# Cross attention rotated by elements, whole-tile scores, a quadrant mask and shifted stage borders

### What does this kernel compute?

```python
x = x + cross(layernorm(x), ctx)            # 16 heads of 8, rotary on q and k, softmax over 128 keys
y = layernorm(x)
for l in range(2):                          # the ffn block, two layers
    h = shift_token(y)                      # second half of the features comes from the token before
    q, k, v = split(h @ wqkv[l])            # 8 heads of 64
    q, k = l2norm(q) * qs[l], l2norm(k) * ks[l]
    q, k = rotary_xpos(q, k)
    p = softmax(8 * q @ k.T + band)         # keys of the own window of 64 tokens and the one before it
    y = y + (p @ v) @ wo[l]
    h = layernorm(shift_token(y)) * g + b
    a, u = split(h @ w1[l] + b1[l])
    y = y + (a * gelu(u)) @ w2[l] + b2[l]
out = x + y

def rotary_cross(q):                        # head of 8, cos and sin tables of 4 frequencies, repeated
    return q * cos + concat(-q[4:8], q[0:4]) * sin
```

### What does the change do?

In the cross attention, q and k are projected plainly and once more with the halves of each head swapped: two matmuls of 128 columns instead of four. A row tile of 32 partitions now holds four whole heads. VectorE makes the rotated q with two multiplies and an add of 128 columns; GpSimd makes the rotated k with a multiply of 256, an add of 128, and a multiply of 512 that writes four copies, each with three of its four heads zeroed by a 0/1 table. A row tile's scores are then one matmul of 512 columns; the transposed scores stay four of 128. The order of TensorE's and VectorE's tasks in a step changes. The band mask of the local attention, one product with the identity over the full array for each of two banks, becomes two products of 64 rows and 64 output rows for each bank. The second layer's local attention starts a step earlier, the last pair of a feed-forward part uses another PSUM bank, the first rotation of the first layer is put later in VectorE's order, some waits at the borders move, and ScalarE calls each function once on a spare column ahead of its stage.

```diff
         F_AT.append(at + NS + F_AFTER_L)
-        at = F_AT[-1] + NP + 1
+        at = F_AT[-1] + NP
     END = F_AT[-1] + NP + F_DOWN
     PREP_W1 = [PREP_X + 4] + [a + PREP_UP for a in L_AT[1:]]
...
         x_stat, x_mv, x_ve, x_rstd, x_norm = (signal(n) for n in ("x_stat", "x_mv", "x_ve", "x_rstd", "x_norm"))
-        x_tr, x_qp, x_kp, x_q, x_k = (signal(n) for n in ("x_tr", "x_qp", "x_kp", "x_q", "x_k"))
-        x_ht, x_kr = signal("x_ht", 2), signal("x_kr", SLABS)
+        x_tr, x_qp, x_kp = (signal(n) for n in ("x_tr", "x_qp", "x_kp"))
+        x_q, x_k = signal("x_q", 3), signal("x_k", 3)
+        x_ht, x_kr = signal("x_ht", 2), signal("x_kr", 2)
         x_vp, x_v, x_bo = signal("x_vp"), signal("x_v"), signal("x_bo")
         x_s, x_max, x_st, x_exp = (signal(n, 2) for n in ("x_s", "x_max", "x_st", "x_exp"))
...
         def ht_bank(g):
-            return LB_QK if g < 2 else LB_HT
+            return BIN if g < 3 else LB_HT
+
+        def down_bank(p):
+            return FB_UP[3] if p == NP - 1 else FB_DOWN
 
...
-                def score(s, j, n):
+                def score(s, j):
                     b, r = s % QKB, slice(ROWS * j, ROWS * (j + 1))
-                    return eng.matmul(ps[:, j, n * 128:(n + 1) * 128], qT[r, b, n, :], kT[r, b, n, :],
+                    return eng.matmul(ps[:, j, :], qT[r, b, :], kT[r, b, :, :].rearrange("p n t -> p (n t)"),
                                       start=True, stop=True)
 
                 def minus_max(u, j):
@@ -369,7 +372,7 @@
 
                 def score_T(u, j, n):
                     b, r = u % QKB, slice(ROWS * j, ROWS * (j + 1))
-                    return eng.matmul(ps[:, j, n * 128:(n + 1) * 128], kT[r, b, n, :], qT[r, b, n, :],
+                    return eng.matmul(ps[:, j, n * 128:(n + 1) * 128], kT[r, b, n, :], qT[r, b, :],
                                       start=False, stop=True, skip_group_check=True)
...
+                    if active(X_S):
+                        for j in mine:
+                            a = score(s, j)
                     for n in range(SLABS):
-                        if active(X_S):
-                            for j in mine:
-                                a = score(s, j, n)
                         if active(X_ST):
                             for j in theirs:
                                 z = score_T(u, j, n)
...
-                    for n in range(SLABS):
-                        mm = eng.matmul(ps[:, bank, n * 128:(n + 1) * 128], wqx[:, i, n, :], hT[:, s % HTB, i, :],
+                    for a in range(2):
+                        mm = eng.matmul(ps[:, bank, a * 128:(a + 1) * 128], wqx[:, i, a, :], hT[:, s % HTB, i, :],
                                         start=True, stop=True)
                     mm.then_inc(done.sem, 1)
...
+                    if t > L_AT[0]:
+                        eng.wait_ge(l_htc.sem, after(l_htc, t - L_AT[0] - 1))
...
@@ -472,20 +479,20 @@
                     scores(0)
                 if active(X_QK):
                     project(1, BK, x_kp, x_kr)
+                if active(X_OUT):
+                    project_out()
+                if active(X_QK):
+                    project(0, BQ, x_qp, x_q)
                 if active(X_TOP):
                     maxima_T()
                 if active(X_ST):
                     project_v()
-                if active(X_OUT):
-                    project_out()
                 if active(X_S) or active(X_ST):
                     scores(1)
-                if active(X_QK):
-                    project(0, BQ, x_qp, x_q)
+                if active(X_PV):
+                    weigh()
                 if active(X_IN):
                     tokens_T()
-                if active(X_PV):
-                    weigh()
...
                     eng.wait_ge(l_htc.sem, after(l_htc, g - 1))
                     eng.wait_ge(y_attn.sem, after(y_attn, g - L_OUT - 1))
-                    if layer == 0 and s == 0:
-                        eng.wait_ge(x_q.sem, after(x_q, NS - 1))
-                    if layer == 0 and s == 2:
+                    if g < 3:
+                        clock = L_AT[0] + t
+                        eng.wait_ge(x_v.sem, after(x_v, min(clock - X_ST, NS - 1)))
+                        eng.wait_ge(x_topc.sem, after(x_topc, min(clock - X_TOP, NS - 1)))
+                    if g == 3:
                         eng.wait_ge(x_exp.sem, after(x_exp, NS - 1, 1))
                     eng.transpose(ps[:, ht_bank(g), 0:128], y_all[:, s, :], ident[:, :]).then_inc(l_ht.sem, 1)
...
                     if s == 0:
                         eng.wait_ge(w_split, (layer + 1) * 2)
                         if layer == 0:
-                            eng.wait_ge(l_htc.sem, after(l_htc, 1))
                             eng.wait_ge(x_q.sem, after(x_q, NS - 1))
...
-                    if s == 0:
-                        if layer == 0:
-                            eng.wait_ge(x_exp.sem, after(x_exp, NS - 1))
-                        else:
-                            eng.wait_ge(y_in.sem, after(y_in, g + NS - 1))
+                    if s == 0 and layer == 0:
+                        eng.wait_ge(x_exp.sem, after(x_exp, NS - 1))
+                    if s == 0 and layer > 0:
+                        eng.wait_ge(y_in.sem, after(y_in, layer * NS + NS - 3))
                     project(ps[:, LB_V, :], s % VB, 2).then_inc(l_vp.sem, 1)
...
                     for c in range(2):
-                        eng.matmul(ps[:, LB_S + c, :], identb[:, :], bandm[:, :], start=True, stop=True)
+                        r = slice(DL * c, DL * (c + 1))
+                        for half in range(2):
+                            eng.matmul(ps[64 * half:64 * (half + 1), LB_S + c, :], identb[r, r], bandm[r, half, :],
+                                       start=True, stop=True)
                     for h in range(HL):
...
+                    if layer > 0 and s == 0:
+                        eng.wait_ge(y_in.sem, after(y_in, layer * NS + NS - 1))
...
@@ -703,7 +715,7 @@
                     for i in range(2):
                         for j in range(NJ):
                             k = rows(j) + (j == NJ - 1)
-                            mm = eng.matmul(ps[:, FB_DOWN, i * 128:(i + 1) * 128],
+                            mm = eng.matmul(ps[:, down_bank(p), i * 128:(i + 1) * 128],
                                             hid[0:k, g % 2, j, i * 128:(i + 1) * 128], w2[0:k, j, :],
...
                     eng.wait_ge(x_k.sem, after(x_k, s - 2))
-                    for n in range(SLABS):
-                        eng.activation(kraw[:, s % 2, n, :], ps[:, BK, n * 128:(n + 1) * 128], ACT.Identity,
-                                       bias=kbias[:, n:n + 1]).then_inc(x_kr.sem, 1)
+                    for a in range(2):
+                        eng.activation(kraw[:, s % 2, a, :], ps[:, BK, a * 128:(a + 1) * 128], ACT.Identity,
+                                       bias=kbias[:, a:a + 1]).then_inc(x_kr.sem, 1)
...
                 if active(L_SCORE):
                     exps()
+                if t - L_SCORE == NS - 1:
+                    eng.activation(spare[:, :], onecol[:, :], ACT.Gelu)
                 if active(L_ROT):
...
                 if active(F_UP):
                     gates(2)
+                if t - F_UP == NP - 1 and layer < LAYERS - 1:
+                    eng.activation(spare[:, :], onecol[:, :], ACT.Exp)
                 if active(F_NORM):
...
@@ -996,19 +1013,14 @@
             eng.tensor_scalar(wx_in[:, 0, :], wx_in[:, 0, :], wqsum[:, 0:1], None, ALU.add).then_inc(setup_q, 1)
             def spread_weights():
                 eng.wait_ge(setup_e, 1)
-                for i, (src, dst) in enumerate(Q_FROM + K_FROM):
-                    half = src * FREQS
-                    eng.tensor_copy(
-                        wqx[:, int(i >= len(Q_FROM)), :, :].rearrange("p n (j f c) -> p (n j) f c", j=TILES, c=COMBOS)[:, :, :, dst],
-                        bc(wx[:, int(i >= len(Q_FROM)), :].rearrange("p (h d) -> p h d", d=DX)[:, :, half:half + FREQS].unsqueeze(3),
-                           [128, HX, FREQS, len(range(*dst.indices(COMBOS)))])).then_inc(setup_w, 1)
+                for dst, src in ((wqx[:, 0, :, :], wx[:, 0, :]), (wqx[:, 1, :, :], wx[:, 1, :]), (perm[:, :, :], ident[:, :])):
+                    heads = src.rearrange("p (n j d) -> p j n d", j=TILES, d=DX)
+                    plain = dst[:, 0, :].rearrange("p (j n d) -> p j n d", n=SLABS, d=DX)
+                    swapped = dst[:, 1, :].rearrange("p (j n d) -> p j n d", n=SLABS, d=DX)
+                    eng.tensor_copy(plain, heads).then_inc(setup_w, 1)
+                    eng.tensor_copy(swapped[:, :, :, 0:HALFX], heads[:, :, :, HALFX:DX]).then_inc(setup_w, 1)
+                    eng.tensor_copy(swapped[:, :, :, HALFX:DX], heads[:, :, :, 0:HALFX]).then_inc(setup_w, 1)
                 eng.wait_ge(const_in, 16 * N_CONST)
-                for c, dst in K_FROM:
-                    half = c * FREQS
```

(106 more changed lines are left out.)

### What does the profiler show before the change?

The page is one execution under the profiler, slowest core; times in us unless marked ns, Lnnn a source line. Parts: engine busy times, 40 slices in busy tenths (PEclk is TensorE's granted clock), DMA queues, the critical chain, the costliest instruction groups (busy, mean ns, idle before and its releaser), DMA issues.

```text
span 964.2 us, 31104 instructions
## 1 busy us (share of the span) xinstructions
PE 910.6 (94%) x11688; PEld 787.7 (82%) x11688; DVE 829.8 (86%) x1636; ACT 701.1 (73%) x1581; POOL 591.2 (61%) x568
## 2 busy tenths in 40 slices
PE   5999999999879999999999899789999999999998
PEld 4888888988657888888888799667788888887998
DVE  4678887887679999999999688689999999998786
ACT  2666666666558888888887666588888888886664
POOL 3444445444367777777778244567777777775563
PEclk9999999999979999999999999899999999999999
DMA  7200100000000000000000000000000000000011
GB/s 205 76 3 3 37 7 3 4 3 4 2 1 2 2 1 2 1 3 1 2 2 2 13 2 1 24 1 2 1 2 1 2 2 2 2 2 2 12 35 46
DMA packets 17740, 12.50 MB, mean 13 GB/s; under 512 B 4876, under 2 KB 16056, under 8 KB 17592
## 3 DMA queue, kind: packets, MB, share of 16 engines
q1 hardware_dynamic: 17592, 10.50, 3.9%
HBM read 8.40 MB, written 2.10 MB: 11 GB/s over the span
## 4 chain that ended last, share of the span: by engine, by line
PE 39%; POOL 23%; DVE 20%; issue 14%; ACT 2%; DVEq 1%; DMA 0%; SPq 0%; POOLq 0%; ACTq 0%
POOL rn L1460 23%; DVE ss L1173 7%; PE ps L467 6%; PE ps L416 6%; PE ps L706 4%; PE ps L362 4%; DVE qT L1215 4%; PE ps L690 2%; PE ps L692 2%; PE ps L691 2%; PE ps L367 2%; PE ps L372 2%; DVE y_all L1242 1%; DVE rot L1197 1%; DVE ssc L1181 1%
## 5 line engine op out<-in xcount | busy, mean ns | idle before, releaser
L1460 POOL TENSOR_TENSOR rn<-ssc,nhalf 128x16 f32<-128x16 f32 x64 | 242.0, 3781 | 33.3 <-DVE ssc L1181 33.1
L1451 POOL TENSOR_TENSOR t<-raw,tab 128x512 f32<-128x512 f32 x128 | 163.3, 1299 | 101.0 <-DVE rot L1197 92.1
L749 ACT ACTIVATE probX<-ps 128x1024 f32<-128x1024 f32 x64 | 67.1, 1049 | 72.4 <-PE ps L372 72.2
L847 ACT ACTIVATE raw<-ps 128x1024 f32<-128x1024 f32 x64 | 65.5, 1023 | 57.8 <-PE ps L510 57.7
L1394 POOL TENSOR_TENSOR kT<-kraw,tabx 128x512 f32<-128x512 f32 x32 | 40.6, 1268 | 97.4 <-ACT kraw L758 97.4
L508 PE MATMUL ps<-wr,hr 128*128 128x512 f32 x192 | 87.4, 455 | 1.6 <-ACT hTl L822 1.0
L1041 DVE TENSOR_REDUCE top<-ps 128x8 f32<-128x1024 f32 x64 | 78.0, 1219 | 11.6 <-PE ps L362 9.5
L569 PEld LDWEIGHTS ps<-kT 64*128 64x128 f32 x1024 | 63.7, 191 | 28.0 <-issue 28.0
L598 PEld LDWEIGHTS ps<-vl,probX 128*64 128x64 f32 x2048 | 64.9, 137 | 23.4 <-issue 21.2
L553 PE MATMUL ps<-ident,rot 128*128 128x128 f32 x512 | 68.4, 278 | 16.5 <-DVE rot L1197 8.6
L553 PEld LDWEIGHTS ps<-ident,rot 128*128 128x128 f32 x512 | 60.4, 143 | 27.4 <-DVE rot L1197 14.8
(11 more groups left out here) (143 smaller groups left out, 2670.8 us busy)
## 6 DMA issues: line engine op xcount, KB each, us to landing
out_dram<-x_all SPq DMA_DIRECT2D x8, 256.0 KB, 2.5
wqkv<-L_ffn_wqkv_dram SPq DMA_DIRECT2D x2, 768.0 KB, 7.1
w<-L_ffn_w_dram SPq DMA_DIRECT2D x2, 341.0 KB
x_all<-x_dram SPq DMA_DIRECT2D x1, 512.0 KB, 5.7
y_all<-ctx_dram SPq DMA_DIRECT2D x1, 512.0 KB, 7.1
wol<-L_ffn_wo_dram SPq DMA_DIRECT2D x2, 256.0 KB, 4.5
x_all<-x_dram SPq DMA_DIRECT2D x1, 256.0 KB, 3.3
y_all<-ctx_dram SPq DMA_DIRECT2D x1, 256.0 KB, 3.7
```

The costliest lines, as they stand in the source:

```text
L1451: eng.tensor_tensor(w[:, :, :, dst], r[:, :, :, src], bc(tab[:, 1:4:2, dst].unsqueeze(2), [128, 2, HL, H2]), ALU.mult)\
L1460: eng.tensor_tensor(rn[:, b, :], ssc[:, b, :], nhalf[:, :], ALU.pow).then_inc(l_rn.sem, 1)
```

### How fast was the old version?

| | us |
|---|---|
| median of three runs | 971.04 |
| the profiled execution's own time | 966.08 |
| its span in the trace | 964.2 |
| TensorE matmuls busy | 910.6 (94%) |
| VectorE busy | 829.8 (86%) |
| ScalarE busy | 701.1 (73%) |
| GpSimd busy | 591.2 (61%) |

### What did the forecast say?

The prediction took VectorE to set the cross attention step at about 6.6 us and to limit the local attention. Its sum was 971 - 19 (cross attention) + 1 (weight preparation) - 6 (borders) = 947 us, range 934 to 960.

### Faster or slower?

New time over old: 0.9604, so faster.

| | before | after |
|---|---|---|
| median, us | 970.65 (965.47 to 972.23, four runs) | 931.16 (930.96 to 931.91, four runs) |
| profiled execution's own time | 966.08 | 931.19 |
| span in the trace | 964.2 | 929.3 |

The ratio is 0.9604, 95% interval 0.9567 to 0.9640: 39.5 us faster by the medians. The two traces are 34.9 us apart. The old kernel's runs scatter over 6.8 us and its profiled execution lies low among them; the new kernel's scatter over 1 us. So about 4.6 us of the 39.5 are in no trace, and what follows explains the 34.9. In two later sets the old kernel took 968.25 to 978.99 us, so 4.6 us is within its own scatter. (One further run of it, 1040.57 us at a mean granted clock of 0.848 where the others show 0.984 or more, is in the slower state of the chip and is left out.)

A forecast was written before the change was run, and what follows sets the result against it.

The forecast's parts named there:

- VectorE will set the step at about 6.6 us: Steady cross attention: about 6.0 us of VectorE work plus waits between dependent instructions set the step; about 0.65 us kept each.
- TensorE's work falls to 6.17 us: Cross attention step of 7.26 us: two projections with half their matmuls give back about 0.55 us each; scores cost the same.
- GpSimd gets about 1 us more and stays below: Cross attention: GpSimd gets about 1 us more work a step and stays below VectorE's step of about 6.6 us.
- Weight preparation gives back 1 us: Cross attention: VectorE's weight preparation, partly hidden in slack before, gives back about 1 us, counted as +1 in the sum.
- The quadrant mask brings nothing: Local attention: limited by VectorE, busy 58.98 of 60 us; the mask takes work only off TensorE and should bring nothing.
- About 6 us at the borders: Borders: reordered tasks, the step saved at the second border and earlier function tables should bring about 6 us together.
- The feared way to a slower kernel: Cross attention scores: a 512-column score holds up matmuls queued behind it, costing about 1.1 us in each half; about 995 us.

### Why was the prediction wrong?

The direction was right, and so was the place of most of the gain, the cross attention. The time was forecast at 947 us (934 to 960), and measured 931.16. The main cause of the gain is that TensorE sets the step of the cross attention, before and after, and has 1.09 us less to project in each: the step went from 7.26 to 6.32 us, and the 31 intervals from 227.6 to 199.3 us. With the projections written twice in the changed kernel the step was 7.21 us and the kernel took 951.25 us, so this part alone is 20.1 us of the 39.5.

**"VectorE will set the step at about 6.6 us" failed.** This is the step that cost most: 0.94 us a step were kept instead of 0.65, 25.4 us over the 27 steady intervals where some 18 were forecast, of the 16 us by which the time was off. I added some 0.6 us to VectorE's 6.0 us of work for waits between dependent instructions, and no row bore that out. In the kernel after, VectorE still waits 0.33 us of each steady step for TensorE, and the three small rotation instructions overlap, so that together they take 0.70 us where the single one took 0.69. The trace before could have told it: there VectorE stood idle for 1.15 us ahead of each reciprocal and worked through its other tasks nearly without a gap. Its list of instructions before the change (start, us, line, in brackets the idle time and its releaser) has the old rotation and then that wait:

```profile
210.16 0.69 DVE L1051 TENSOR_TENSOR qT<-ps,tabx 128x512 f32<-128x512 f32 x1
212.00 0.96 DVE L1058 RECIPROCAL rsx<-ps 128x128 f32<-128x128 f32 x1 [1.15 <-PE ps L467]
```

**The changed order of the tasks was given no term in the step.** The prediction never asked what the new order does, and 6.6 us is close to what the rotation gives without it: with both engines' old order the step was 6.65 us and the kernel took 944.90 us. That nearness is chance: VectorE was not the limit there either, it idled 0.36 us ahead of the reciprocal in most steps, and a loop through both engines set the 6.65 us. In the old order the projection of q and the token transposes lie between the second half of the scores and the weighing, in a loop that goes on through the reciprocal and the first maxima. The new TensorE order takes them out; the whole of it gives 0.25 us a step, and which of its moves gives how much was not tried. Rotating q ahead of the second maxima, where VectorE would be idle, gives another 0.08 (with the rotation alone put back the step was 6.40 us). On this way from the old kernel to the new, 0.61 us come from the rotation and its projections and 0.33 us from the order. On the other way, the order and the rotation give 0.05 us with the projections still written twice (7.26 to 7.21 us) and the projections 0.89. So the order is worth much only once the projections are short, and how the gain divides depends on which of the two is changed first.

**"TensorE's work falls to 6.17 us" was nearly right.** It fell to 6.32. The projections gave the full 1.09 us; the token transposes behind the weighing take 0.37 us instead of 0.22.

**"GpSimd gets about 1 us more and stays below" was right.** It was busy 24.71 of 50 us before, 3.6 us a step, and 34.79 after, 4.4 us a step.

**"Weight preparation gives back 1 us" was wrong.** The steps that hold it exceeded the steady step by 3.5 us in all before and by 3.2 us after. The slack did go: VectorE has no idle time ahead of the reciprocal in these steps. With the projections written twice they exceeded the steady step by 0.4 us only.

**"The quadrant mask brings nothing" was wrong.** VectorE's busy share of 98% was taken to mean that TensorE's work is free there. TensorE was also busy in all of the 60 us, and the step drifted from 8.18 to 8.27 us. With the full mask put back the kernel took 935.85 us, 4.7 us more: ScalarE's squares then came 0.03 us before VectorE's sum of them, where the quadrant mask leaves 0.38 us. The two layers' local attention became 3.2 us shorter between the traces.

**"About 6 us at the borders" was right in size.** The two borders are 2.6 and 2.9 us shorter, 5.5 together; with the step at the second border, the early function calls and the place of the first rotation put back, the span was 5.9 us longer and the median 8.1. How it divides among the three is open. A further 2.9 us stand in the last four intervals of the cross attention, where the local attention has begun; no run with a part put back lost more than 0.3 us of it. For 1.7 us of it the cause is seen: TensorE was idle for 3.35 us in the last interval of the old kernel, and its weighing took 3.64 us at the lower clock. With those three parts put back it was idle for the same 3.35 us, the weighing took 1.96 us, and the interval was 7.86 instead of 9.54 us. Why the clock fell in the one and not in the other is open.

**The start was left out.** The first reciprocal comes 2.2 us later, 43.8 instead of 41.6. The clock stays low for longer, as the last section shows.

**The feared way to a slower kernel did not happen.** A score of 512 columns could have held up the matmuls behind it. In TensorE's list of instructions after the change, two scores (L365) start at 170.13 and run 0.70 us, and short transposed scores of the other row tiles (L375) start from 170.35 on:

```profile
170.13 0.70 PE L365 MATMUL ps<-kT,qT 32*128 32x512 f32 x2
170.35 0.49 PE L375 MATMUL ps<-qT,kT 32*128 32x128 f32 x6
```

With the scores as four matmuls of 128 columns the step was the same 6.32 us. The Trainium skill, "TensorE: Matmul & The Clock Gate", The mechanism, says that matmuls in different row groups run in the array at the same time; by that rule merged and split scores cost the same, and the trace agrees.

The sum: forecast was 24 us less. The traces add 8.1 us up to the last reciprocal (28.3 - 2.2 against 18: 7.4 in the steady intervals, 2.9 in the last four, less 2.2 at the start) and 3.2 us for the mask, take 0.5 us at the borders, and 4.6 us lie between the medians and the traces, which is scatter of the old kernel's runs and no effect that a trace shows: 24 + 8.1 + 3.2 - 0.5 + 4.6 = 39.4 of the measured 39.5 us.

### What carries over to other kernels?

If one engine is full and the next one idles in front of a fixed instruction, read the room of the second from that idle time and add nothing for waits that no row shows. Then ask which loops through several engines the step holds, and which task a changed order takes out of them: here TensorE's new order, with a projection and two transposes out of the loop from scores through the reciprocal and the maxima, was worth a quarter of the step's gain, and without it the loop, not one engine, would have held the step at 6.65 us. Where two engines are both over 98% busy, the work of the one off the chain is not free: here 0.09 us a step hung on it.

### What did the runs show of the hardware?

**Less work at the start kept TensorE at the lower clock for longer.** The chain of waits of the kernel before, at the start, has a projection (x8) at 1.09 us from 18 us on:

```profile
18.17 1.09 PE ps L416 x8
```

In the kernel after, the same number of records takes 2.00 us, until at least 32.76 us; the product with the maxima (L370), which took 0.61 us at 30.44, takes 0.33 at 35.40:

```profile
18.26 2.00 PE ps L419 x8
...
30.44 0.61 PE ps L370 x2
...
32.76 2.00 PE ps L419 x8
...
35.40 0.33 PE ps L370 x2
```

With the projections written twice, 16 records take 1.98 us at 18.16 already:

```profile
18.16 1.98 PE ps L419 x16
```

Nearly twice the duration for the same work is the lower of the two levels, 1.2 instead of 2.4 GHz. The granted clock reads 1.00 in all of these stretches, so at the start it has to be read from durations. Between 12 and 17 us TensorE was busy 3.07 of 5 us in the kernel after, 3.75 before and 3.89 with the double projections; from 17 to 24 us it was busy 7.00 of 7 us in the kernel after, and the clock stayed low all the same. With q rotated after the second maxima the clock rose, fell and rose again: single records of the transposed scores took 416 ns until 38.7 us and 270 ns from 39.1 us, then TensorE was idle for 1.85 us while VectorE rotated q,

```profile
41.95 0.39 PE L370 MATMUL ps<-topD,onesb 32*128 32x512 bf16 x2 [1.85 <-DVE qT L1067]
```

and from 42.7 us they took 417 ns again, the projection 2.00 us at 43.76, until they were back at 270 ns at 46.4 us. That kernel's first reciprocal came at 49.5 us. And the changed kernel, with fewer matmuls, reached its first reciprocal 2.8 us later than the one with twice the projections. What decides the moment is not settled by these runs. The Trainium skill, "TensorE: Matmul & The Clock Gate", What's actually happening, says that "the default state is throttled, and activity releases the throttle"; the low level at the start agrees, with 2.00 against 1.09 us.

**A VectorE instruction was held by a GpSimd one.** With both engines' old order the normalisation of 128 columns took 841 ns where GpSimd's multiply of k started 0.03 us behind it, and in the changed kernel 337 ns where the multiply started 0.18 us behind it. It cost nothing in the step: one step of the old order in which it took 339 ns was 6.70 us long, as the others. The Trainium skill, "SBUF — State Buffer", SBUF: two separate sides, says that the two engines share a pair of ports. A GpSimd instruction and a VectorE one that needs this pair (in a mode with two ports, for one) exclude each other, and the one that starts first has the pair until it ends. By that rule a normalisation that is held ends only after the multiply, and the trace agrees: the multiply runs from 160.93 to 161.66, the normalisation from 160.90 to 161.74. The two start within 0.03 us of each other in the records, so which of them held the lock first cannot be read from them.
